# Expert products of a routed layer: two tiles per transpose, hidden product in half-array tiles, bias at evacuation, weights loaded ahead

## The chip, the cores and the metric

The kernel runs on one core of a Trainium2 chip. The metric is device time in microseconds, median of three executions; 1156.44 us before the change (1150.08 to 1157.53). A profile is one more execution, with its own time. The core has TensorE (PE; its weight loads are listed as PEld), VectorE (DVE), ScalarE (ACT), GpSimd (POOL) and SyncE (SP), which here only issues DMAs. They run at the same time and wait for each other through semaphores.

## The reference

Three blocks, each adding to h of shape 32 x 64 x 64: a four-layer Fourier operator on 32 channels, linear attention with 16 heads over h taken as rows of 64 numbers, and a layer of 64 experts of which each token uses two. The change is in the last one:

```python
def _L0_ffn_ref(x, Wr, br, W1, b1, W2, b2):
    D_IN, D_HID, D_OUT = (64, 128, 64)
    N_EXPERTS, TOP_K = (64, 2)
    xf = x.reshape(-1, D)
    logits = xf @ Wr + br
    topk_logits, topk_idx = jax.lax.top_k(logits, TOP_K)
    gates = jax.nn.softmax(topk_logits, axis=1)
    combine = jnp.zeros((T, E), xf.dtype).at[jnp.arange(T)[:, None], topk_idx].add(gates)
    for e in range(E):
        h = jax.nn.relu(xf @ W1[e] + b1[e])
        y = h @ W2[e] + b2[e]
        out = out + combine[:, e:e + 1] * y
```

There are T = 2048 tokens of 64 numbers, all in fp32.

## The kernel before

The program is written by hand, engine by engine; each engine runs its own list in order, and `wait_ge` on a semaphore is all that orders them. The stages in time: the Fourier layers (to about 845 us), the result written to DRAM and read back as `res` (L337, L340), attention (small products at L1092 to L1135), routing (L1143 and a long VectorE part), then the experts.

**Slots.** Routing gives each of the 4096 (token, expert) pairs a row of the DRAM tensor `slots_x`, 96 tiles of 128 rows (`SLOT_TILES`): one tile per expert first, and up to 32 more, whose expert numbers VectorE computes and writes as `texp`. SyncE reads the 32 numbers into registers (L361, 32 times a register operation and a range check). GpSimd writes the tokens into their slots with 32 indirect DMAs (L412, `scattered`), and after the expert phase collects the results from `slots_y` with 32 more (L428). VectorE then weighs and adds them, and SyncE writes the output (L381).

**Expert phase.** 24 groups (`GROUPS`) of four tiles. For a group, `s` being its place among four:
- SyncE loads the tokens, 512 rows of 64, to `xg` (L355, 128 KB, four buffers) once the transposes of four groups before are done, and then, behind a wait for the outputs of an earlier group (`yg_full`), the weights of a group to `wt` (four buffers): one DMA of 384 KB for the first 16 groups (L351), four of 96 KB with addresses from registers for the last 8 (L346). A weight row holds W2 (64 columns) and W1 (128 columns); row 64 of the W1 part is b1.
- TensorE transposes each tile (L1163, four of 128x64 into 64x128), ScalarE copies all four to `xgt` (L522; row 64 of `xgt` is a constant 1, rows 65 to 127 are 0).
- TensorE forms the hidden units (L1173, four products over 128 rows), ScalarE applies relu in one instruction (L526) to `hid`.
- TensorE forms the outputs (L1181, four products, 64 columns each), VectorE copies them to `yg` (L855, two buffers), GpSimd writes them to `slots_y` (L417).

TensorE's order in iteration g is: transposes of group g+2, hidden of g+1, outputs of g. An fp32 product is two instructions in the trace, an fp32 transpose one. Loops are real loops (`Fori`) of four groups, with the ends written out.

The prediction also speaks of two products of the Fourier layers: L1008 (128 rows, 512 columns, full array) and L1028 (`rows`: products over 64 rows, alternating between array rows 0 to 63 and 64 to 127 and between two banks).

Of the kernel before, what the change touches and what calls it, by code (L numbers as in the profile page):

```python
# [77 lines left out]
def vit_tower(nc, x, lift_w, fw, w_w, scales, q_w, q_b, W_qkv, b_qkv, kln_w, kln_b, vln_w, vln_b,  # L78
              W_proj, b_proj, Wr, br, wexp, b2, c_tri, c_pid, c_fxs, c_fyw, c_txs, c_tyx, c_ident, c_avg, c_grid, c_mask, c_iota,
# [6 lines left out]
    with ctx:  # L86
# [75 lines left out]
        wt = wflat[:, 0:3072].rearrange("p (s k n) -> p s k n", s=4, k=4)  # L162
# [63 lines left out]
        wd_in = [sem(f"wd_in{s}") for s in range(4)]  # L226
        wt_in, xg_in = [sem(f"wt_in{s}") for s in range(4)], [sem(f"xg_in{s}") for s in range(4)]
        yg_out = [sem("yg_out0"), sem("yg_out1")]
        xg_turned, xgt_ready, hid_full, hid_ready = sem("xg_turned"), sem("xgt_ready"), sem("hid_full"), sem("hid_ready")
        yg_full, yg_ready = sem("yg_full"), sem("yg_ready")  # L230
# [17 lines left out]
        def _(sp):  # L248
# [95 lines left out]
            def weights(s, es):  # L344
                for k in range(4):
                    sp.dma_start(wt[:, s, k, :], wexp[bass.ds(es[k], 1), :, :].rearrange("e p n -> (e p) n")).then_inc(wd_in[s], 16)  # L346

            def first_weights(i, s):

                e = bass.ds(i * 16 + s * 4, 4)  # L350
                sp.dma_start(wt[:, s], wexp[e, :, :].rearrange("e p n -> p e n")).then_inc(wt_in[s], 16)  # L351

            def tokens(i, s):
                rows = slots_x[bass.ds((i * 4 + s) * 512, 512), :].rearrange("(k p) n -> p k n", k=4)
                sp.dma_start(xg[:, s, :].rearrange("p (k n) -> p k n", k=4), rows).then_inc(xg_in[s], 16)  # L355

            for s in range(4):
                first_weights(0, s)
# [4 lines left out]
                                                          max_val=EXPERTS - 1)[1]  # L363
            sp.wait_ge(scattered, 32 * 16)
            for s in range(4):
                tokens(0, s)
            with sp.Fori(1, EXPERTS // 16) as i:
                for s in range(4):
# [4 lines left out]
            for i in range(EXPERTS // 16, GROUPS // 4):  # L373
                for s in range(4):
                    sp.wait_ge(xg_turned, i * 4 + s - 3)
                    tokens(i, s)
                    sp.wait_ge(yg_full, i * 4 + s - 2)
                    weights(s, es[(i * 4 + s) * 4 - EXPERTS:][:4])
# [7 lines left out]
        def _(pool):  # L386
# [8 lines left out]
            for h in range(2):  # L395
# [5 lines left out]
            fills = ((xt[64:65, :], 1.0), (rt[64:65, :], 1.0), (ones_m[:, :], 1.0), (xgt[64:128, :, :], 0.0),  # L401
                     (xgt[64:65, :, :], 1.0), (run[0][:, 0:64], 0.0), (run[1][:, 0:64], 0.0), (before[:, 0:64], 0.0))
# [12 lines left out]
            def send(i, s):  # L415
                pool.wait_ge(yg_ready, i * 4 + s + 3)
                pool.dma_start(slots_y[bass.ds((i * 4 + s) * 512, 512), :].rearrange("(k p) n -> p k n", k=4),  # L417
                               yg[:, s % 2, :].rearrange("p (k n) -> p k n", k=4)).then_inc(yg_out[s % 2], 16)

            with pool.Fori(0, GROUPS // 4) as i:  # L420
                for s in range(4):
                    send(i, s)
            for s in range(2):
                pool.wait_ge(yg_out[s], GROUPS // 2 * 16)
# [8 lines left out]
        def _(act):  # L433
# [86 lines left out]
            def turned(i, s):  # L520
                act.wait_ge(xg_turned, i * 4 + s + 1)
                act.activation(xgt[0:64, s % 2, :], PA[s % 2][0:64, :], ACT.Copy).then_inc(xgt_ready, 1)  # L522

            def units(i, s):
                act.wait_ge(hid_full, i * 4 + s + 1)
                act.activation(hid[:, s % 2, :], PB[s % 2][:, :], ACT.Relu).then_inc(hid_ready, 1)  # L526

            def group(i, s, last):
                if s < 2 or not last:

                    act.wait_ge(hid_full, i * 4 + s + 1)
                    turned(i + (s + 2) // 4, (s + 2) % 4)
                if s < 3 or not last:
                    act.wait_ge(yg_full, i * 4 + s + 1)
                    units(i + (s + 1) // 4, (s + 1) % 4)

            turned(0, 0)
            turned(0, 1)
            units(0, 0)
            with act.Fori(0, GROUPS // 4 - 1) as i:  # L540
                for s in range(4):
                    group(i, s, False)
            for s in range(4):
                group(GROUPS // 4 - 1, s, True)

        @block.vector
        def _(dve):
# [303 lines left out]
            def outputs(i, s, wait=True):  # L851
                dve.wait_ge(yg_full, i * 4 + s + 2)
                if wait:
                    dve.wait_ge(yg_out[s % 2], i * 32 + (s // 2) * 16)
# [423 lines left out]
```

## Time and profile before

| | us |
|---|---|
| median of 3 runs | 1156.44 |
| profiled execution, time | 1158.15 |
| its span | 1156.5 |
| TensorE busy in the span | 795.2 (69%) |
| VectorE busy | 621.9 (54%) |
| ScalarE busy | 380.8 (33%) |
| GpSimd busy | 90.6 (8%) |

Busy time counts the work of an engine, not its waiting, branching or DMA issuing. "Idle before" an instruction is the engine's pause ahead of it, with what ended the pause. The chain of waits follows the last instruction back to what released it, again and again. A windows row gives, for one stretch, the busy us (and instructions) of PE, PEld, DVE, ACT and POOL, then the granted TensorE clock (1.00 is 2.4 GHz, 0.50 is 1.2 GHz), the share in which the 16 DMA engines were busy, and GB/s. Names: `big` and `pool` are the two large SBUF areas, `banks` is PSUM; 64*128 ahead of a shape is the part of the array used (rows*columns).

### The profile page before, as it was taken

The page shows a single profiled execution, that of the slowest core. Times are in us where ns is not written, and L with a number is a line of the kernel's source. Part 1 is how long each engine was busy: PE and PEld are TensorE (multiplying, and loading weights), DVE is VectorE, ACT ScalarE, POOL GpSimd, SP SyncE. Part 2 cuts the span into 40 slices and gives each one's busy share as a digit, 9 for nine tenths or more (in the row PEclk, how much of TensorE's full clock was granted, in tenths as well). Part 3 has the DMA queues.
Part 4 walks back from the last instruction along what each step waited for, and adds up shares of the span by engine and source line. Part 5 has one row for each costly group of instructions (what it writes and reads, how often), then busy time and mean ns, then how long its engine had stood idle before and what let it go on. Part 6 is the DMA issues. An engine that isn't in the chain of part 4 may idle for free.

```text
span 1156.5 us, 22158 instructions
## 1 busy us (share of the span) xinstructions
PE 795.2 (69%) x9913; PEld 470.9 (41%) x9914; DVE 621.9 (54%) x726; ACT 380.8 (33%) x504; POOL 90.6 (8%) x107
## 2 busy tenths in 40 slices
PE   5879994676899756679995666799960663019730
PEld 3546761114555411255552114455510562019730
DVE  1356657974666489556655894666521646501111
ACT  0313448601333493113336902233340301004300
POOL 1000000000000000000000000000001000552265
PEclk7557675787999978879997787899985655559965
DMA  7100001013000000310000003000003000018811
GB/s 256 57 9 9 6 3 55 1 56 112 1 1 2 1 1 1 111 57 1 2 1 1 1 1 112 1 2 1 1 14 90 1 1 0 17 43 235 221 31 37
DMA packets 43014, 44.89 MB, mean 39 GB/s; under 512 B 21757, under 2 KB 37546, under 8 KB 42666
## 3 DMA queue, kind: packets, MB, share of 16 engines
q1 hardware_dynamic: 39434, 35.11, 10.1%
q0 software_dynamic: 3488, 8.39, 2.3%
q8 instruction: 77, 1.26, 0.4%
q14 instruction: 15, 0.12, 0.0%
HBM read 35.10 MB, written 8.39 MB: 38 GB/s over the span
## 4 chain that ended last, share of the span: by engine, by line
PE 64%; DVE 18%; issue 5%; POOL 5%; DMA 4%; ACT 1%; SPq 1%; POOLq 0%; DVEq 0%
PE banks L1008 15%; PE banks L1028 14%; PE banks L927 6%; DVE pool L571 5%; PE banks L942 5%; PE banks L999 5%; PE banks L1017 3%; DVE pool L562 3%; POOL slots_x L412 3%; DVE pool L613 3%; POOL big L428 2%; PE banks L983 2%; PE banks L1173 2%; PE banks L966 2%; PE banks L1085 1%
## 5 line engine op out<-in xcount | busy, mean ns | idle before, releaser
L455 ACT ACTIVATE big<-banks,cur 128x512 f32<-128x512 f32 x256 | 161.4, 684 | 329.0 <-PE banks L1028 328.7
L619 DVE BATCH_NORM_STATS2 pool<-big 128x6 f32<-128x512 f32 x256 | 162.7, 678 | 170.2 <-ACT big L455 170.0
L1008 PE MATMUL banks<-big,cur 128*128 128x512 f32 x384 | 194.4, 630 | 0.0
L1028 PEld LDWEIGHTS banks<-tyx,pool 64*128 64x128 f32 x2048 | 141.6, 212 | 99.9 <-issue 69.2
L1028 PE MATMUL banks<-tyx,pool 64*128 64x128 f32 x2048 | 164.4, 310 | 12.6 <-DVE pool L613 12.6
L927 PE MATMUL banks<-pool,fyw 32*32 32x512 f32 x1536 | 83.2, 900 | 86.6 <-DVE pool L571 63.5
L613 DVE STREAM_TRANSPOSE pool<-banks 128x2048 f32<-128x2048 f32 x32 | 117.2, 3661 | 19.2 <-PE banks L999 19.2
L562 DVE STREAM_TRANSPOSE pool<-big 128x1024 f32<-128x1024 f32 x96 | 112.3, 1238 | 19.1 <-PE banks L927 13.7
L440 ACT ACTIVATE big<-big,bn 128x1024 f32<-128x1024 f32 x96 | 109.0, 1226 | 0.0
L1008 PEld LDWEIGHTS banks<-big,cur 128*128 128x128 f32 x384 | 67.0, 195 | 63.2 <-issue 54.7
L448 ACT ACTIVATE pool<-pool 32x768 f32<-32x768 f32 x48 | 40.3, 840 | 145.9 <-DMA pool<-in_L_tok_fw 145.0
L927 PEld LDWEIGHTS banks<-pool,fyw 32*32 32x32 f32 x1536 | 24.3, 125 | 138.2 <-issue 113.2
L406 POOL MEMSET big<- 128x64 f32 (+4 forms) x8 | 6.2, 771 | 859.5 <-ACT pool L489 859.1
L942 PE MATMUL banks<-pool,fxs 64*64 64x384 f32 x384 | 68.1, 834 | 7.6 <-DVEq L575 7.6
L571 DVE STREAM_TRANSPOSE pool<-banks 128x1024 f32<-128x1024 f32 x48 | 57.0, 1228 | 15.9 <-PE banks L942 15.3
L999 PE MATMUL banks<-pool,txs 32*64 32x192 f32 x2048 | 56.5, 360 | 12.8 <-DVE pool L613 9.3
L855 DVE COPY big<-banks 128x256 f32<-128x256 f32 x24 | 10.2, 426 | 94.6 <-PE banks L1181 62.5
L1163 PE MATMUL banks<-ident,pool 128*64 128x128 f32 x96 | 15.7, 292 | 59.6 <-DMA pool<-slots_x 53.5
L601 DVE STREAM_TRANSPOSE pool<-banks 128x2048 f32<-128x2048 f32 x12 | 27.3, 2302 | 47.2 <-PE banks L966 37.6
L999 PEld LDWEIGHTS banks<-pool,txs 32*64 32x64 f32 x2048 | 42.6, 145 | 23.5 <-DVE pool L613 12.4
L522 ACT ACTIVATE big<-banks 64x512 f32<-64x512 f32 x24 | 14.2, 592 | 88.8 <-PE banks L1163 88.8
L1017 PE MATMUL banks<-pool,big 7*128 7x512 f32 x128 | 41.3, 799 | 0.4 <-DMA pool<-const_grid 0.4
(164 smaller groups left out, 688.2 us busy)
## 6 DMA issues: line engine op xcount, KB each, us to landing
pool<-in_L_tok_fw SPq DMA_DIRECT2D x24, 768.0 KB, 5.4
pool<-in_L_ffn_W SPq DMA_DIRECT2D x16, 384.0 KB, 4.1
slots_x<-big POOLq DMA_DIRECT2D x2, 1536.0 KB, 7.7
pool<-slots_x SPq DMA_DIRECT2D x24, 128.0 KB, 3.6
slots_y<-big POOLq DMA_DIRECT2D x24, 128.0 KB, 3.3
pool<-in_L_ffn_W SPq DMA_DIRECT2D x32, 96.0 KB, 2.6
pool<-in_x SPq DMA_DIRECT2D x64, 8.0 KB
big<-in_x SPq DMA_DIRECT2D x4, 128.0 KB, 3.1
```

The lines of the kernel that those rows point to most:

```text
L440: act.activation(v, v, ACT.Relu, bias=bn[:, 9:10], scale=bn[:, 8:9]).then_inc(v_ready, 1)
L455: act.activation(dst, P[c % 2].rearrange("p (h n) -> p h n", h=2), ACT.Identity, bias=cur[:, 128:129]).then_inc(free, 1)
L562: dve.transpose(vt[:, (2 * j + i // 2) % 3, o:o + 1024], big[:, j, i * 1024:(i + 1) * 1024]).then_inc(vt_ready, 1)
L571: dve.transpose(dx[:, q:q + 2].rearrange("p q c f -> p (q c) f"), P[:, :].rearrange("p (q x c) -> p q c x", q=2, c=16)).then_inc(free, 1)
L613: dve.transpose(dst, src).then_inc(z_free, 1)
L619: dve.bn_stats(stats[:, (2 * p + a) * NC + c, :], src).then_inc(stat_done, 1)
L927: last = pe.matmul((PA + PB)[q][m, :], fyw[r, h * 32:(h + 1) * 32], src[r, h, :, c], start=(h == 0), stop=(h == 1))
L942: last = pe.matmul(P[c][k * 64:(k + 1) * 64, 0:384], fxs[m, r * 64:(r + 1) * 64], src, start=(r == 0), stop=(r == 1))
L999: last = pe.matmul(o, txs[m, r * 128 + t * 64:r * 128 + t * 64 + 64], ysp[m, :, r, h * 16:(h + 1) * 16, j * 4:j * 4 + 4], start=(r == 0), ...
L1008: pe.matmul(P[c % 2][:, :], cur[:, 0:128], src, start=True, stop=False)
L1017: pe.matmul((PC, PD)[a][b][:, :], lmix[r, :], pix[r, c // 4, (c % 4) * 256:(c % 4) * 256 + 512], start=True, stop=False)
L1028: last = pe.matmul(o, zt[m, p % 2, c * 4 + k, :], tyx[m, :], start=False, stop=(k == 3))
```

## The change

- All weights live in SBUF. W2, W1 and b1 of the 64 experts come in five DMAs (4.2 MB) as soon as the area they go to is free (`pixels_sent`). The 32 further tiles get two DMAs each (128x65: W2 and b1; 64x128: W1) right after the expert numbers are read, ahead of the first token load on SyncE.
- One transpose of 128x128 turns two tiles: tile k even lands in rows 0 to 63, odd in rows 64 to 127. `xgt` has no rows of constants any more.
- The hidden product of a tile runs over 64 rows, alternating between array halves and between two banks; bank pairs PB and PD take turns by group.
- b1 is added at evacuation: ScalarE does tiles 0 and 2 (relu with bias), VectorE tiles 1 and 3 (add, max), each as one instruction per tile.
- `yg` and `yg_out` have four buffers. All loops of the phase are written out.

```diff
-        xgt = tail(1024).rearrange("p (s n) -> p s n", s=2)
+        xgt = tail(512).rearrange("p (s n) -> p s n", s=2)
-        yg = tail(512).rearrange("p (s n) -> p s n", s=2)
+        yg = tail(1024).rearrange("p (s n) -> p s n", s=4)
...
+            sp.wait_ge(pixels_sent, 64)
+            for n in range(4):
+                sp.dma_start(pool_[:, 9216 + n * 2048:11264 + n * 2048], w_first[:, n * 2048:(n + 1) * 2048]).then_inc(first_sent, 16)
+            sp.dma_start(b1_first, w_first[:, 8192:8256]).then_inc(first_sent, 16)
...
+            for n in range(SLOT_TILES - EXPERTS):
+                r, e = slice((n % 2) * 64, (n % 2 + 1) * 64), bass.ds(es[n], 1)
+                sp.dma_start(w12[:, n, :], w_two[e, :, :].rearrange("e p n -> (e p) n")).then_inc(wd_in[n // 4], 16)
+                sp.dma_start(w1_all[EXPERTS // 2 + n // 2][r, :], w_one[e, :, :].rearrange("e p n -> (e p) n")).then_inc(wd_in[n // 4], 16)
             sp.wait_ge(scattered, 32 * 16)
-            for s in range(4):
-                tokens(0, s)
-            with sp.Fori(1, EXPERTS // 16) as i:
-                for s in range(4):
-                    sp.wait_ge(xg_turned, i * 4 + s - 3)
-                    tokens(i, s)
-                    sp.wait_ge(yg_full, i * 4 + s - 2)
-                    first_weights(i, s)
...
+            for g in range(GROUPS):
+                if g > 3:
+                    sp.wait_ge(xg_turned, g - 3)
+                tokens(g)
...
+            def turned(g):
+                act.wait_ge(xg_turned, g + 1)
+                if g > 1:
+                    act.wait_ge(hid_full, g - 1)
+                act.activation(xgt[:, g % 2, :], PA[g % 2][:, 0:256], ACT.Copy).then_inc(xgt_ready, 1)
+
+            def units(g):
+                act.wait_ge(hid_full, g + 1)
+                if g > 1:
+                    act.wait_ge(yg_full, g - 1)
+                for k in (0, 2):
+                    done = act.activation(hid[:, g % 2, k * 128:(k + 1) * 128], (PB, PD)[g % 2][0][:, k * 64:k * 64 + 128],
+                                          ACT.Relu, bias=b1_all[4 * g + k])
+                done.then_inc(hid_ready, 1)
...
+                for k in (1, 3):
+                    done = dve.tensor_scalar(hid[:, g % 2, k * 128:(k + 1) * 128], (PB, PD)[g % 2][1][:, k * 64 - 64:k * 64 + 64],
+                                             b1_all[4 * g + k], 0.0, ALU.add, ALU.max)
+                done.then_inc(odd_ready, 1)
...
+            def turn(g):
+                pe.wait_ge(xg_in[g % 4], g // 4 * 16 + 16)
+                if g > 1:
+                    pe.wait_ge(xgt_ready, g - 1)
+                for k in range(2):
+                    last = pe.transpose(PA[g % 2][:, k * 128:(k + 1) * 128], xg[:, g % 4, k * 128:(k + 1) * 128], ident[:, :])
+                last.then_inc(xg_turned, 1)
...
                 for k in range(4):
-                    last = pe.matmul(PB[s % 2][:, k * 128:(k + 1) * 128], wt[:, s, k, 64:192],
-                                     xgt[:, s % 2, k * 128:(k + 1) * 128], start=True, stop=True)
+                    r, o = slice((k % 2) * 64, (k % 2 + 1) * 64), slice(k // 2 * 128, (k // 2 + 1) * 128)
+                    last = pe.matmul((PB, PD)[g % 2][k % 2][:, o], w1_all[2 * g + k // 2][r, :], xgt[r, g % 2, o], start=True,
+                                     stop=True)
+                last.then_inc(hid_full, 1)
```

TensorE, one group of the loop before (after the first iteration's branch):

```order
840 L1163 MATMUL banks<-ident,pool 64x128 [waits xgt_ready,xg_in3]
841 L1163 MATMUL banks<-ident,pool 64x128 x3
842 L1171 REGISTER_ALU [waits wt_in2,hid_ready]
843 L1173 MATMUL banks<-big,pool 128x128 [waits xgt_ready]
844 L1173 MATMUL banks<-big,pool 128x128 x3
845 L1181 MATMUL banks<-pool,big 128x64 [waits yg_ready,hid_ready]
846 L1181 MATMUL banks<-pool,big 128x64 x3
```

and the same place in the changed kernel, where L1165 is the transpose, L1177 the hidden product and L1187 the output product:

```order
842 L1165 MATMUL banks<-ident,pool 128x128 [waits xgt_ready,xg_in0]
843 L1165 MATMUL banks<-ident,pool 128x128
844 L1177 MATMUL banks<-big,pool 128x128 [waits odd_ready,hid_ready,xgt_ready]
845 L1177 MATMUL banks<-big,pool 128x128 x3
846 L1187 MATMUL banks<-pool,big 128x64 [waits yg_ready,odd_ready,hid_ready]
847 L1187 MATMUL banks<-pool,big 128x64 x3
```

Two transposes stand where four did, there is no wait for weights, and both products wait for two engines (`hid_ready` from ScalarE, `odd_ready` from VectorE).

SyncE before, between the expert numbers and the loop:

```order
116 L361 TENSOR_LOAD texp [waits texp_ready]
117 L361 ISA x64
118 L355 DMA pool<-slots_x 128x4x64 [waits scattered]
119 L355 DMA pool<-slots_x 128x4x64 x3
120 L367 UNCONDITIONAL_BRANCH
121 L367 ISA
122 L355 ISA [waits xg_turned]
123 L355 DMA pool<-slots_x 128x4x64
124 L371 REGISTER_ALU
125 L351 ISA [waits yg_full]
126 L351 DMA pool<-in_L_ffn_W 128x4x192
```

and in the changed kernel, the first rows of that place and its end (64 loads lie between the numbers and the first tokens):

```order
118 L360 TENSOR_LOAD texp [waits texp_ready]
119 L360 ISA x64
120 L365 ISA
121 L365 DMA pool<-in_w_two 128x65
122 L366 ISA
123 L366 DMA pool<-in_L_ffn_W 64x128
124 L365 ISA
...
246 L366 ISA
247 L366 DMA pool<-in_L_ffn_W 64x128
248 L357 DMA pool<-slots_x 128x4x64 [waits scattered]
249 L357 DMA pool<-slots_x 128x4x64 x3
250 L357 DMA pool<-slots_x 128x4x64 [waits xg_turned] x20
```

The weight loads of the loop have moved ahead of the wait for `scattered`.

## Rows read from the trace of the kernel before

**Rows 1.** windows: stretch, length, PE, PEld, DVE, ACT, POOL busy (instructions), clock, DMA share, GB/s
```profile
1005.00:1034.00 29.00, 0.00 (x0) 0.00 (x0) 0.00 (x0) 0.00 (x0) 21.06 (x22) 0.50 0.07 26
...
1041.00:1082.00 41.00, 36.20 (x322) 35.24 (x322) 6.69 (x16) 19.04 (x32) 11.33 (x15) 1.00 0.89 241
...
1085.50:1103.00 17.50, 14.10 (x124) 13.59 (x122) 2.97 (x7) 6.55 (x11) 4.51 (x6) 1.00 0.59 158
```

**Rows 2.** chain of waits: start us, us, what
```profile
1033.95 2.30 DMA pool<-slots_x
1036.38 1.89 PE banks L1163 x8
...
1104.61 2.43 DMA slots_y<-big
1107.88 0.99 POOL big L428
```

**Rows 3.** groups, 1033 to 1108: columns as on the page, part 5
```profile
L526 ACT ACTIVATE big<-banks 128x512 f32<-128x512 f32 x24 | 14.4, 598 | 10.9 <-PE banks L1173 10.9
...
L855 DVE COPY big<-banks 128x256 f32<-128x256 f32 x24 | 10.2, 426 | 94.6 <-PE banks L1181 62.5 <-DMA slots_y<-big 32.1
```

**Rows 4.** timeline of TensorE: start, length, engine, line, operands, count
```profile
1042.71 0.60 PE L1163 MATMUL banks<-ident,pool 128*64 128x128 f32 x4
1043.15 1.06 PE L1173 MATMUL banks<-big,pool 128*128 128x128 f32 x8
1044.04 1.00 PE L1181 MATMUL banks<-pool,big 128*128 128x64 f32 x8
1044.88 0.60 PE L1163 MATMUL banks<-ident,pool 128*64 128x128 f32 x4
...
1101.77 0.72 PE L1181 MATMUL banks<-pool,big 128*128 128x64 f32 x5
```

**Rows 5.** line L355 (token loads), and TensorE after a late one
```profile
DMA to landing us min/median/max: 2.1/3.6/5.2
...
1081.51 0.60 PE L1163 MATMUL banks<-ident,pool 128*64 128x128 f32 x4 [2.19 <-issue]
1081.94 1.82 PE L1173 MATMUL banks<-big,pool 128*128 128x128 f32 x8
```

**Rows 6.** SyncE: line L361, a wait (us, times, longest), timeline
```profile
L361 SPq SEQ_ASSERT  x32: 18/18/37, 996.9 to 1005.1; - x32
...
SPq L355 <- DMA slots_x<-big,slot: 28.8, 1, 28.8
...
1071.67 1.90 SPq L346 DMA_DIRECT2D pool<-in_L_ffn_W  x4
```

**Rows 7.** timeline of TensorE: full and half-array products in turn
```profile
817.62 1.13 PE L1008 MATMUL banks<-big,cur 128*128 128x512 f32 x2
...
818.59 0.59 PE L1008 MATMUL banks<-big,cur 128*128 128x512 f32 x1
...
819.02 0.59 PE L1008 MATMUL banks<-big,cur 128*128 128x512 f32 x1
...
819.54 1.16 PE L1028 MATMUL banks<-tyx,pool 64*128 64x128 f32 x16
820.63 0.70 PE L1008 MATMUL banks<-big,cur 128*128 128x512 f32 x1
```

**Rows 8.** groups, 860 to 1000: small instructions
```profile
L494 ACT ACTIVATE big<-big 128x16 f32<-128x16 f32 x2 | 0.4, 216 | 37.0 <-DVEq L727 37.0
...
L805 DVE TENSOR_TENSOR big<-big,banks 128x64 f32<-128x64 f32 x16 | 3.5, 220 | 1.9 <-PE banks L1153 1.4
```

**Rows 9.** windows elsewhere: TensorE busy, and its granted clock
```profile
157.00:164.00 7.00, 7.00 (x44) 4.86 (x42) 2.57 (x4) 2.61 (x5) 0.00 (x0) 0.50 0.01 2
920.00:940.00 20.00, 19.10 (x180) 18.79 (x178) 9.14 (x12) 0.00 (x0) 0.00 (x0) 0.50 0.00 1
815.00:838.00 23.00, 23.00 (x150) 12.34 (x150) 10.29 (x16) 9.84 (x16) 0.00 (x0) 1.00 0.00 1
```

More of the change, by code:

```diff
@@ L546, in _ @@
+            units(0)
+            for g in range(GROUPS):
+                if g + 2 < GROUPS:
+                    turned(g + 2)
+                if g + 1 < GROUPS:
+                    if (g + 1) * 4 >= EXPERTS:
+                        act.wait_ge(wd_in[g + 1 - EXPERTS // 4], 128)
+                    units(g + 1)
         @block.vector
         def _(dve):
-            for s, n in ((a_free, 2), (b_free, 2), (c_free, 2), (d_free, 2), (v_free, 4),
-                         (yg_ready, 2), (hid_ready, 1), (yg_full, 1)):
+            for s, n in ((a_free, 2), (b_free, 2), (c_free, 2), (d_free, 2), (v_free, 4)):
@@ L1177, in outputs @@
-            def outputs(i, s):
-                pe.wait_ge(hid_ready, i * 4 + s + 2)
-                pe.wait_ge(yg_ready, i * 4 + s + 1)
-                for k in range(4):
-                    last = pe.matmul(PC[s % 2][:, k * 64:(k + 1) * 64], hid[:, s % 2, k * 128:(k + 1) * 128],
-                                     wt[:, s, k, 0:64], start=True, stop=True)
-                last.then_inc(yg_full, 1)
-            def group(i, s, further=False, last=False):
-                if s < 2 or not last:
-                    pe.wait_ge(xgt_ready, i * 4 + s + 1)
-                    turn(i + (s + 2) // 4, (s + 2) % 4)
-                if s < 3 or not last:
-                    pe.wait_ge(hid_ready, i * 4 + s + 1)
-                    hidden(i + (s + 1) // 4, (s + 1) % 4, further)
-                outputs(i, s)
@@ L1193, in _ @@
[L1193 to L1205 removed]
+            def turn(g):
+                pe.wait_ge(xg_in[g % 4], g // 4 * 16 + 16)
+                if g > 1:
+                    pe.wait_ge(xgt_ready, g - 1)
+                for k in range(2):
+                    last = pe.transpose(PA[g % 2][:, k * 128:(k + 1) * 128], xg[:, g % 4, k * 128:(k + 1) * 128], ident[:, :])
+                last.then_inc(xg_turned, 1)
@@ new lines, in outputs @@
+            def outputs(g):
+                pe.wait_ge(hid_ready, g + 1)
+                pe.wait_ge(odd_ready, g + 1)
+                if g > 1:
+                    pe.wait_ge(yg_ready, g - 1)
+                for k in range(4):
+                    last = pe.matmul(PC[g % 2][:, k * 64:(k + 1) * 64], hid[:, g % 2, k * 128:(k + 1) * 128], w2_all[4 * g + k],
+                                     start=True, stop=True)
+                last.then_inc(yg_full, 1)
+            pe.wait_ge(first_sent, 80)
@@ L1207, in _ @@
+            turn(0)
+            turn(1)
+            hidden(0)
+            for g in range(GROUPS):
+                if g + 2 < GROUPS:
+                    turn(g + 2)
+                if g + 1 < GROUPS:
+                    hidden(g + 1)
+                outputs(g)
             pe.wait_ge(comb_ready, 1)
-            pe.wait_ge(yg_ready, GROUPS + 2)
+            pe.wait_ge(yg_ready, GROUPS)
             tokens_to_columns(comb, PB + PC, ct_full)
```

151 lines of the change are left out of this document (57 added, 94 removed).

## The prediction

> **What bounds the kernel now.** I read the page first, for the order of the stages, then the windows of the last 160 us, then the chain of waits, then the groups and the timeline of the expert phase. The profiled execution took 1158.15 us for a span of 1156.5, so 1.65 lie outside the span. The median of the three runs is 1156.44; the profiled one lies 1.7 above it. Everything up to about 1034 us is a chain that the edits do not shorten: Fourier layers, attention, routing, and then the 32 indirect writes of GpSimd (1005 to 1034 is GpSimd alone, 21.06 us busy) [rows 1]. Expert work starts when the last of these writes has landed: SyncE issues the first token load at 1033.95, that load lands 2.30 later, and the first transposes run at 1036.38. It ends when the last result is in DRAM: issued at 1104.61, landed 2.43 later, first indirect read at 1107.88 [rows 2]. From there 32 serial reads of GpSimd follow, which the change leaves alone. So the change is worth what it does to one interval, 1033.95 to 1107.88. There are 24 groups of four tiles in it.
>
> In that interval TensorE is the main engine: 36.20 of 41 us busy between 1041 and 1082, 14.10 of 17.5 between 1085.5 and 1103 [rows 1]. ScalarE has two instructions a group of about 0.6 us (598 ns for the hidden units), VectorE one of 426 [rows 3]. An undisturbed group is TensorE back to back: transposes start at 1042.71, the hidden products at 1043.15, the outputs at 1044.04, the next transposes at 1044.88. Start to start that is 0.44 + 0.89 + 0.84 = 2.17 us [rows 4]. The interval from 1042.71 to the end of the last output product (1101.77 + 0.72 = 1102.49, [rows 4]) is 59.8 us; 22 full groups and the two last parts at 2.17 would be about 51. The missing 9 us are waits for tokens and a stretch at half clock: token loads take 2.1 to 5.2 us to land while the DMA engines are 0.89 busy, and after one of 5.2 us TensorE stood still for 2.19 and its clock then fell: the hidden block after it took 1.82 in place of 1.06 [rows 1, 4, 5].
>
> **The change part by part.** (1) Weights. The sixteen 384 KB loads and 32 loads of 96 KB leave the loop. The first 64 experts come as 4.2 MB after the residual loads, 100 us before use, with nothing else for SyncE to do until the expert numbers are there; I cost them at 0 because attention reads no DRAM then. Without that cover they would cost their transfer, about 4.2 MB at the loop's 241 GB/s = 17 us [rows 1]. (2) The other 32 tiles' weights become 64 small loads with addresses from registers, and they stand on SyncE's queue ahead of the first token load. SyncE has read the last of the 32 expert numbers at 1005.1, and before the change it then waits 28.8 us for the scatter. That wait is the only cover. Four such loads took 1.90 us from the first's start to the last's end, the last lasting about 0.33, so one every (1.90 - 0.33) / 3 = 0.52 us. 64 x 0.52 = 33.3, 1005.1 + 33.3 = 1038.4: the first token load goes out about 4.4 us late [rows 6]. Bounds: the gap vanishes if an issue of a smaller load costs under 0.45 (64 x 0.45 = 28.8), and 0.6 each would make it 9.6 late. I take the row, since it is the same kind of load. So the first transpose moves from 1036.4 to 1040.8 (1036.38 + 4.4).
>
> (3) Transposes. Two 128x128 take the place of four of 64 columns. Four took 0.44, 0.11 each; the 128-column weight load inside the output product also passes every 0.11 (0.89 us for eight). I take 2 x 0.11 = 0.22; upper bound 0.44, if a wider one costs twice [rows 4].
>
> (4) Hidden product. Four products of 64 rows, alternating between the two halves of the array. The inverse transform does just this at L1028: eight such products, 16 records, 819.54 to 820.63, 1.09 us beside 0.89 for four full ones [rows 7]. The same rows show what changing between full and half tiles costs. Full 512-column records follow each other at 0.43 (818.16, being 817.62 + 1.13 - 0.59, then 818.59 and 819.02), but the first one needs 0.54, and from the last to the first half tile it is 0.52. So entering half mode costs 0.09, and the first weights of the new mode are not loaded ahead, 0.11 more each way. The eight products themselves then take seven more steps of about 0.11 and one stream: for four products that is 0.09 + 0.21 + 3 x 0.11 = 0.63. The return costs the output block 0.1 of drain and 0.11 of unhidden load; the output's own 0.84 gives 1.03. A period is 0.22 + 0.63 + 1.03 = 1.88 us in place of 2.17. Lower bound: no switching cost, 0.22 + 0.55 + 0.84 = 1.61; upper: wide transposes double, 2.10.
> The Trainium skill says the same of the switch (TensorEngine Tiling (Array Packing), Key Properties: "Changing tiling mode (not just tile) drains the TensorE"), and its Theoretical Speedup table gives up to 2x for half-array tiles. By the table alone the period would be 1.61; with the drain, as the rows have it, 1.88. The trace agrees with the drain.
>
> (5) Evacuation. The bias moves from a row of ones into the evacuation, so it costs an instruction per tile: ScalarE one of 128x256 and two of 128x128, VectorE two of 128x128 and its copy. ScalarE needs 216 ns for 16 columns and 598 for 512, so about 0.77 ns a column: 0.40 + 2 x 0.30 = 1.0 us. VectorE needs 220 ns for 64 columns and 426 for 256: 2 x 0.29 + 0.43 = 1.01 us [rows 3, 8]. Both lie under 1.88, and the hidden units of a group are wanted only after another output block, transposes and hidden block (1.9 us later), so I cost them at 0. What is queued behind: VectorE's units stand ahead of the copy of the previous outputs, which TensorE wants two groups later.
>
> (6) Four result buffers, and tokens no longer behind weights on SyncE. VectorE's waits for result DMAs and TensorE's for tokens go; a buffer now has 4 x 1.88 = 7.5 us against at most 5.2 of landing. The DMA bytes per group fall from 640 to 256 KB. GpSimd's 0.75 us a group stay hidden.
>
> **The sum**, against the profiled execution. First transpose 1040.8. From there to the fourth group's transposes it was 6.3 us; a little less work at half clock, I take 5.8: 1046.6. 21 periods of 1.88 = 39.5: 1086.1. Then hidden and outputs (1.66) and the last outputs (0.9): 1088.6, where it was 1102.5. The copy (0.43), 0.7 to GpSimd's issue and 3.27 from issue to the first indirect read (1107.88 - 1104.61) give 1093.1. Gain 14.8 us, of which 4.4 were already paid to the queue: 1158.15 - 14.8 = 1143.4. Against the median, 1.7 lower: 1142, 1.3% faster.
>
> **The rivals.**
> A. Cheaper than the rows: no switching cost (22 x 0.27 = 6 us less) or loads that issue fast enough to hide (4.4 less). 1132 to 1138. Against it: both prices are read from equal instructions.
> B. The chain through evacuation sets the pace. TensorE waits for two engines now, and at the start of each block for three semaphores. If the period stays 2.17, 22 x 0.29 = 6.4 us more: 1148.5; at 2.4, 1153.5. For it: VectorE's share of a group doubles. Against it: 1.0 of 1.88.
> The Trainium skill warns of it (TensorEngine Tiling (Array Packing), PSUM Bottleneck: after tiling the copy out of PSUM may become the bottleneck, to be spread over ScalarE and VectorE).
> C. Slower: the clock. All of the period is at 1.00 now, but TensorE was 19.10 of 20 us busy from 920 to 940 with attention's small products at 0.50, and 7.00 of 7 from 157 to 164 with L1028 beside a seven-row product, also 0.50. Against it, L1028 beside a full product stays at 1.00 for 23 us [rows 9], and the output block is unchanged. If the whole expert phase ran at half clock (the hidden block of 1081.94 took 1.7 times its usual length [rows 5]), 22 periods would cost up to 1.88 more each: 1142 + 41 = 1183. It decides from a mean period of 2.55 (14.8 / 22 = 0.67 more), that is with about a third of the phase at half clock.
> D. The edits do not do what they say: tokens stay late although the weights are gone, so the pace stays at 2.7 and the late queue is lost on top: 1160. Against it: landing was 2.3 when the engines were idle [rows 2].
>
> **How the numbers follow.** This forecast (1137 to 1147) 0.50, A 0.18, B 0.18, C 0.10, D 0.04. A measurement here can tell about 1% from no change: 1144.9 and 1168. Faster: A and three quarters of the forecast, 0.56. Within 1%: the rest of the forecast, B, D and the light third of C, 0.37. Slower: 0.07. The range 1133 to 1154 leaves out the far end of A, a little of B, and C and D.
>
> **What would show it.** SyncE's first token load at 1038.4 against 1033.95; half-tile hidden blocks of 0.6 and output blocks of 1.03, a period of 1.88; granted clock 1.00 from about 1045 on; no TensorE wait for tokens; last result landed near 1092. It would be wrong if the period is over 2.1 with a wait for ScalarE or VectorE ahead of it, if the clock falls inside the phase, or if the chain before 1005 has changed length by the 4.2 MB.

## The result, and the profile after

| | before | after |
|---|---|---|
| median, us (lowest to highest), four executions each | 1156.99 (1150.08 to 1158.91) | 1183.39 (1181.91 to 1190.49) |
| ratio, 95% interval | | 1.0255 (1.0216 to 1.0294) |
| profiled execution, its span | 1158.15, 1156.5 | 1183.45, 1181.7 |
| first token load issued | 1033.95 | 1042.15 |
| first transpose | 1036.38 | 1044.76 |
| first indirect read of `slots_y` | 1107.88 | 1132.71 |

The change made the kernel 2.6% slower. That is rival C, the clock, to which the prediction gave 0.10.

Windows of the kernel after (columns as in [rows 1]): the pause ahead of the expert phase, then its first 15 us, then three of its stretches.

```profile
1020.00:1044.00 24.00, 0.00 (x0) 0.00 (x0) 0.00 (x0) 0.00 (x0) 6.42 (x7) 0.50 0.27 66
1044.50:1060.00 15.50, 15.24 (x79) 12.15 (x80) 4.23 (x13) 5.31 (x16) 2.34 (x3) 0.50 0.39 89
1060.00:1080.00 20.00, 20.00 (x107) 16.89 (x106) 5.71 (x17) 5.56 (x17) 4.26 (x6) 0.50 0.31 73
1080.00:1100.00 20.00, 20.00 (x106) 16.67 (x104) 6.13 (x18) 5.69 (x17) 3.99 (x6) 0.50 0.34 80
1100.00:1120.00 20.00, 20.00 (x106) 17.00 (x106) 5.87 (x18) 6.08 (x18) 4.50 (x6) 0.50 0.25 60
```

TensorE is 20.00 of 20 us busy, where it was 36.20 of 41 before [rows 1]. The DMA share fell from 0.89 to about 0.3. But the granted clock is 0.50 (1.2 GHz) from the first group to the last, where before it was 1.00 (2.4 GHz) in most of the phase [rows 1]. VectorE and ScalarE are busy for less than a third of the time, so neither sets the pace.

Groups of the page of the kernel after (columns as in [rows 3]), with one of its DMA issues (last number: median us to landing), and then, from the waits, the one row in which TensorE waits for a DMA (us in total, times, longest):

```profile
L1165 PE MATMUL banks<-ident,pool 128*128 128x128 f32 x48 | 15.3, 424 | 64.8 <-DMA pool<-slots_x 64.8
L844 DVE TENSOR_SCALAR big<-banks,pool 128x128 f32<-128x128 f32 x48 | 14.7, 348 | 79.6 <-PE banks L1177 79.6
...
L1187 PE MATMUL banks<-pool,big 128*128 128x64 f32 x192 | 46.9, 428 | 0.0
L512 ACT ACTIVATE big<-banks 128x256 f32<-128x256 f32 x24 | 9.3, 386 | 112.3 <-PE banks L1165 112.3
...
pool<-slots_x SPq DMA_DIRECT2D x24, 128.0 KB, 2.2
```

```profile
PE banks L1165 <- DMA pool<-slots_x: 64.8, 1, 64.8
```

TensorE waits once for tokens, at the start, and never ahead of an output block; tokens land in 2.2 us where they took 3.6 [rows 5].

Timeline of the kernel after, one group: transposes, hidden products, outputs, and what ScalarE and VectorE do with the hidden units.

```profile
1061.13 0.63 PE L1165 MATMUL banks<-ident,pool 128*128 128x128 f32 x2
1061.69 1.23 PE L1177 MATMUL banks<-big,pool 64*128 64x128 f32 x8
1062.85 1.97 PE L1187 MATMUL banks<-pool,big 128*128 128x64 f32 x8
1062.97 0.63 ACT L519 ACTIVATE big<-banks,pool 128x128 f32<-128x128 f32 x2 [0.78 <-PE banks L1177]
1062.97 0.61 DVE L844 TENSOR_SCALAR big<-banks,pool 128x128 f32<-128x128 f32 x2 [1.17 <-PE banks L1177]
1064.61 0.64 PE L1165 MATMUL banks<-ident,pool 128*128 128x128 f32 x2
```

Start to start: 0.56 + 1.16 + 1.76 = 3.48 us, where it was 2.17 [rows 4]. The phase has 22 groups with all three blocks: 76.6 us.

SyncE's queue in the kernel after: the first of the 64 late weight loads (L365 and L366 in turn), one pair from the middle, the last, and the first token load (L357).

```profile
1000.80 0.36 SPq L365 DMA_DIRECT2D pool<-in_w_two  x1
...
1009.17 0.47 SPq L366 DMA_DIRECT2D pool<-in_L_ffn_W  x1
1009.83 0.45 SPq L365 DMA_DIRECT2D pool<-in_w_two  x1
1010.46 0.47 SPq L366 DMA_DIRECT2D pool<-in_L_ffn_W  x1
...
1041.63 0.47 SPq L366 DMA_DIRECT2D pool<-in_L_ffn_W  x1
1042.15 65.24 SPq L357 DMA_DIRECT2D pool<-slots_x  x24
```

A pair takes 1.29 us (1009.17 to 1010.46) and all 64 take 41.35 (1042.15 - 1000.80), 0.646 each, where the forecast had 0.52.

**A ruler for the experiments.** The chain ahead of the expert phase varies from execution to execution by some 20 us without any edit there: SyncE's read of `texp` starts at 994.52 in the profile before, at 990.02 after, and between 981 and 1003 in the runs below. I therefore compare the interval from that read to the first indirect read of `slots_y`. I call this interval the ruler. It holds all that the change touches in the last stage, and 48.5 to 49.0 us follow it in every profile. Before it is 1107.88 - 994.52 = 113.4 us, after 1132.71 - 990.02 = 142.7: 29.3 longer, where the medians differ by 26.4. Each ruler is one execution. Where a run has several, its median agrees with the ruler in sign, but not closely: 14.7 us shorter than before for e12 where the ruler says 19.5, and in the worst case (e8) 27.2 longer where it says 17.5. So differences of a few us between rulers need a second witness. Medians are over all executions, ratios over the fast ones alone.

### The profile page after: what moved, and what is told of

It is laid out like the page before. It is cut to its first block, busy times and chain, and to the rows that moved or that the text cites. A ratio compares the mean times of both kernels' runs of the same rounds, so it can differ in the third digit from the quotient of the medians.

```text
span 1181.7 us, 22009 instructions
## 1 busy us (share of the span) xinstructions
PE 813.9 (69%) x9865; PEld 480.7 (41%) x9866; DVE 635.9 (54%) x774; ACT 376.4 (32%) x528; POOL 89.2 (8%) x105
## 4 chain that ended last, share of the span: by engine, by line
PE 64%; DVE 19%; issue 5%; SPq 5%; DMA 3%; POOL 3%; ACT 1%; POOLq 0%; DVEq 0%
PE banks L1009 15%; PE banks L1029 13%; PE banks L928 6%; DVE pool L559 5%; PE banks L1000 5%; PE banks L943 4%; PE banks L1187 4%; DVE pool L550 4%; PE banks L1018 3%; POOL big L416 2%; DVE pool L601 2%; PE banks L1177 2%; PE banks L984 2%; PE banks L967 2%; SPq L366 1%
## 5 line engine op out<-in xcount | busy, mean ns | idle before, releaser
L398 POOL MEMSET big<- 128x64 f32 (+2 forms) x6 | 4.3, 710 | 855.1 <-ACT pool L477 854.8
L1000 PE MATMUL banks<-pool,txs 32*64 32x192 f32 x2048 | 55.5, 355 | 12.5 <-DVE pool L601 9.3
L1165 PE MATMUL banks<-ident,pool 128*128 128x128 f32 x48 | 15.3, 424 | 64.8 <-DMA pool<-slots_x 64.8
L844 DVE TENSOR_SCALAR big<-banks,pool 128x128 f32<-128x128 f32 x48 | 14.7, 348 | 79.6 <-PE banks L1177 79.6
L1187 PE MATMUL banks<-pool,big 128*128 128x64 f32 x192 | 46.9, 428 | 0.0
L512 ACT ACTIVATE big<-banks 128x256 f32<-128x256 f32 x24 | 9.3, 386 | 112.3 <-PE banks L1165 112.3
```

Source lines behind the costliest of these rows:

```text
L1000: last = pe.matmul(o, txs[m, r * 128 + t * 64:r * 128 + t * 64 + 64], ysp[m, :, r, h * 16:(h + 1) * 16, j * 4:j * 4 + 4], start=(r == 0), ...
L1187: last = pe.matmul(PC[g % 2][:, k * 64:(k + 1) * 64], hid[:, g % 2, k * 128:(k + 1) * 128], w2_all[4 * g + k], start=True, stop=True)
```

## The experiments

**Which part of the group keeps the clock down?** Two runs alter the hidden product of the kernel after and one that of the kernel before. In all three the hidden product is not that of the reference: e1 adds the products of two tiles, e2 forms the odd tiles' units from the even tiles' rows, e3 leaves out the bias row.

```diff
 e1 (after): all 128 rows in each product, two tiles' rows mixed
-                    r, o = slice((k % 2) * 64, (k % 2 + 1) * 64), slice(k // 2 * 128, (k // 2 + 1) * 128)
+                    r, o = slice(0, 128), slice(k // 2 * 128, (k // 2 + 1) * 128)
 e2 (after): always the upper half of the array, so tiles never overlap
+                    r, o = slice(0, 64), slice(k // 2 * 128, (k // 2 + 1) * 128)
 e3 (before): 64 rows in place of 128, nothing else; the bias row is left out
-                    last = pe.matmul(PB[s % 2][:, k * 128:(k + 1) * 128], wt[:, s, k, 64:192],
-                                     xgt[:, s % 2, k * 128:(k + 1) * 128], start=True, stop=True)
+                    last = pe.matmul(PB[s % 2][:, k * 128:(k + 1) * 128], wt[0:64, s, k, 64:192],
+                                     xgt[0:64, s % 2, k * 128:(k + 1) * 128], start=True, stop=True)
```

> The changed kernel with one edit: each hidden product runs over all 128 rows of its weight pair and token pair (so it adds two tiles' products; a changed computation, the count of instructions is the same). Theory R (the clock stays at 1.2 GHz because half of the array's rows do the hidden product, or because two halves share one stream time): the clock rises to 1.00 in the expert phase, the hidden block takes 0.89 us as before, the period is 0.22 + 0.89 + 0.84 = 1.95 and the kernel gains (3.48 - 1.95) x 22 = 34 us on the changed one: about 1150. Theory T (the start of the phase is too sparse, so that the clock never rises): still 0.50, period near 3.9 us, about 1192.

> The changed kernel with one edit: all four hidden products use rows 0 to 63 (so the odd tiles are computed from the even tiles' data; a changed computation, the count of instructions is the same). They can no longer run side by side, so the array streams for twice as long, with half of its rows. Theory R1 (rows in use decide): clock stays 0.50, period 3.48 + 0.43 x 2 - about 0.0 = 4.2 us, about 1200. Theory S (share of time in which something streams decides): it rises to 1.00 and the period is about 0.22 + 0.2 + 0.89 + 1.03 = 2.3, about 1157.

> The kernel before with one edit: its hidden product runs over rows 0 to 63 only (bias row left out; everything else as it was). Theory R1 (rows in use decide): the clock falls to 0.50 in the expert phase, a group costs about twice 2.17 to 2.5, and the kernel is some 35 to 50 us slower than before. Theory S (streaming time decides): the clock stays 1.00, only mode switches are added (0.2 to 0.4 us a group, 5 to 9 us).

Each is one execution (before beside them: 1153.14): 1156.54, 1212.72 and 1214.20 us. The ruler gives 109.1, 163.1 and 160.5. Windows of e1:

```profile
1051.76:1056.00 4.24, 4.17 (x18) 3.60 (x19) 0.61 (x2) 1.67 (x5) 0.00 (x0) 0.50 0.56 125
1056.10:1066.00 9.90, 9.90 (x92) 9.90 (x92) 5.18 (x15) 5.00 (x15) 3.09 (x4) 1.00 0.51 118
```

Window of e3:

```profile
1060.00:1080.00 20.00, 20.00 (x87) 17.27 (x86) 1.70 (x4) 4.89 (x9) 3.58 (x5) 0.50 0.53 141
```

e1 keeps every other part of the change, and its clock rises 4.3 us after the first transpose. e3 keeps every part of the kernel before but the number of rows. Before, the clock rose at 1041.1; in e3 it stays at 0.50 with TensorE busy without a gap. So it is the 64-row products that keep it down, not the other edits and not the alternation of halves: e2, which never alternates, stays at 0.50 too. (In all runs a 64-row product also brings a change from full to half tiles and back with it. No run has the one without the other, so which of the two counts stays open.) e2 also prices what running two half tiles at once brings: its hidden block takes 2.00 us where the kernel after needs 1.16, both at 0.50.

**What does the queue cost?** e4 issues 40 late loads ahead of the tokens and the other 24 behind the tokens of groups 4 to 15.

```diff
-            for n in range(SLOT_TILES - EXPERTS):
+            def late(n):
...
+            for n in range(20):
+                late(n)
...
                 tokens(g)
+                if 3 < g < 16:
+                    late(16 + g)
```

> The changed kernel with the 64 late weight loads split: 40 ahead of the first token load, 24 two at a time behind the token loads of groups 4 to 15. The first token load should go out when the scatter has landed (about 12.6 us earlier than at 1042.15, as the scatter landed near 1029.5), the clock stays at 0.50 and the period at 3.48: about 12 us less than the changed kernel, 1171. If the 64 loads did not set the start, nothing moves.

1163.60 us. The ruler gives 130.2, 12.5 less than the kernel after; the clock stays at 0.50 and the period at 3.49. The first token goes out 39.4 us behind the read of `texp`, as in the kernel before (1033.95 - 994.52), where the kernel after took 52.1.

**Can the half-array group hold a clock that is already up?** e5 is e4 with eight full-array products of 512 columns, whose results nobody reads, between the scatter and the first transposes. e6 puts two small full-array products into each group instead.

```diff
 e5
+            pe.wait_ge(scattered, 32 * 16)
+            for n in range(8):
+                pe.matmul(PA[1][:, :], ident[:, :], kv[:, 0:512], start=True, stop=True)
             turn(0)
 e6, in outputs(g)
+                for n in range(2):
+                    pe.matmul(PC[g % 2][:, 256:384], ident[:, :], kv[:, 0:128], start=True, stop=True)
```

> The kernel with the split weight loads (e4_tokens_first) plus eight full-array fp32 products of 512 columns (filler, result unused) on TensorE once the scatter has landed, just ahead of the first transposes. They take about 10 us (four at 1.7 us, then 0.86) and raise the clock; the first transposes come about 5 us later. Theory T (only the rise is missing, a clock once up is held): clock 1.00 through the phase, period 1.88, about 1163.6 + 5 - 22 x 1.6 = 1133. Theory R (the half-array group itself is too little to hold the clock): the clock falls back to 0.50 within a few groups, period 3.48, about 1163.6 + 5 - 3 = 1166.

> e4_tokens_first plus two full-array fp32 products of 128 columns (filler, result unused) ahead of each group's output products: the half-array hidden products stay. Theory R, as a share over the group: the full rows' share rises from (0.22 + 0.84) / 1.88 to (0.22 + 0.43 + 0.84) / 2.3, the clock rises to 1.00 and the period is about 2.3: 1163.6 - 22 x (3.48 - 2.3) = 1138. If it is the half mode as such that keeps the clock down, whatever stands beside it: clock 0.50, period 3.48 + 0.86 = 4.3, about 1182.

e5: 1139.68 us (before beside it: 1151.74), ruler 99.4, although the filler itself delays the first transposes by 6.3 us (8.9 instead of 2.6 behind the first token load). Windows of e5:

```profile
1029.50:1033.00 3.50, 3.50 (x4) 1.49 (x5) 0.00 (x0) 0.00 (x0) 0.00 (x0) 0.50 0.68 155
1034.00:1038.00 4.00, 4.00 (x11) 1.81 (x10) 0.00 (x0) 0.00 (x0) 0.00 (x0) 1.00 0.00 0
1040.00:1060.00 20.00, 20.00 (x191) 16.83 (x191) 10.98 (x32) 11.02 (x33) 6.92 (x10) 1.00 0.67 161
1060.00:1080.00 20.00, 20.00 (x191) 17.11 (x190) 10.99 (x32) 10.75 (x32) 8.18 (x11) 1.00 0.57 136
```

The half-array group that does not raise the clock holds it at 1.00 for the whole phase. The level depends on where the clock stood when the phase began. e6 shows the other way: with the two added full-array products the group does raise the clock, but only after 40 us at 0.50 with a period of 4.33; then it runs at 1.00 with 2.35; 1158.78 us in all, ruler 121.1.

**The same product without half tiles.** e7 is e4 with `xgt` spread over 128 rows: the two tiles' tokens stand in their own halves and the other half is zero, so that a full-array product with both tiles' weights gives the right units. ScalarE's copy becomes two instructions.

```diff
-                    last = pe.matmul((PB, PD)[g % 2][k % 2][:, o], w1_all[2 * g + k // 2][r, :], xgt[r, g % 2, o], start=True,
+                    last = pe.matmul((PB, PD)[g % 2][k % 2][:, o], w1_all[2 * g + k // 2][:, :], xgt[:, g % 2, k * 128:(k + 1) * 128], start=True,
```

> e4_tokens_first, but the hidden product of each tile runs over all 128 rows: its weights are the stacked pair, its tokens stand in one half of the rows and zeros in the other (written once); ScalarE copies the two halves of a transposed pair in two instructions. No half-array product is left. Theory R: clock 1.00, period 0.22 + 0.89 + 0.84 = 1.95 to 1.96 (as in e1_full_rows, 1.96 measured) if ScalarE keeps up (2 x 0.39 + 0.63 = 1.4 us a group), start as early as in e4_tokens_first: expert interval 17 us shorter than before, so about 1140 beside 1157 (ratio 0.985). If zeros don't count for the clock: 0.50 and about 1180.

1141.90 us (1136.35 to 1150.23), ratio 0.9892 (0.9818 to 0.9966); ruler 97.4. Windows of e7:

```profile
1044.50:1050.50 6.00, 5.62 (x26) 4.97 (x25) 1.00 (x4) 3.18 (x10) 0.00 (x0) 0.50 0.44 99
1051.00:1070.00 19.00, 19.00 (x178) 19.00 (x176) 9.76 (x28) 13.28 (x38) 7.23 (x10) 1.00 0.69 161
```

The clock rises by itself, 6.3 us after the first transpose. Zeros in half of the rows do not stop it.

**Warming up during the scatter, when TensorE has nothing to do.** The same filler behind `slot_ready` lies beside GpSimd's scatter. With 41 of them (56 ahead of the late queue of the kernel after) it ended 4 to 5 us before the first transpose.

```diff
+            pe.wait_ge(slot_ready, 2)
+            for n in range(41):
+                pe.matmul(PA[1][:, :], ident[:, :], kv[:, 0:512], start=True, stop=True)
             turn(0)
```

e8 is this on e4, e9 on the kernel after (56), e10 on the kernel before, e11 on e7.

> e4_tokens_first plus 41 full-array fp32 products of 512 columns (filler, result unused) on TensorE in the time in which it otherwise waits for the scatter; sized to end when the first tokens land, so that nothing is delayed. If a clock that is up when the phase begins is held by the half-array groups (as e5_warm_start showed once): clock 1.00, period 1.90; the interval from reading the expert numbers to the first indirect read is 99.4 (e5) less e5's delay of 6.5, 92.9, against 113.4 before: about 20 us faster than before, ratio 0.982. If e5 was luck of one execution: several executions with the clock at 0.50 and 1160 or more.

> The changed kernel as it is, with one addition: 56 such filler products until its late tokens land. Nothing else. If the clock at the start is the whole of the loss but for the queue: interval 92.9 + 12.6 (late tokens) = 105.5 against 142.7 for the changed kernel and 113.4 before, so about 8 us faster than before, ratio 0.993, and 37 us faster than the changed kernel. If the half-array groups cannot hold the clock: near 1183.

> The kernel before with 41 such filler products ahead of its first transposes and nothing else. Its groups raise the clock themselves 4.7 us after the start, so a warm start is worth half of that: 2 to 4 us, ratio 0.997. A gain of 10 us or more would say that the gain of e8 is not due to the changed expert phase.

> e7_zero_halves plus the 41 filler products. Its phase began cold for 6.3 us, so a warm start is worth about 3 us: interval 97.4 - 3 = 94, ratio 0.984, 1 to 2 us behind e8 by its longer period (1.96 against 1.90).

| | filler ends before the first transpose | ratio to before | ruler | clock in the phase |
|---|---|---|---|---|
| e8 | 3.84 us | 1.0226 (1.0176 to 1.0277) | 130.9 | falls at 1043.5, stays 0.50 |
| e9 | 4.93 | 1.0304 (1.0244 to 1.0363) | 142.8 | falls at 1039.9, stays 0.50 |
| e10 | 5.08 | 1.0019 (0.9982 to 1.0055) | 114.4 | falls at 1032.4, up at 1039.3 |
| e11 | 4.69 | 0.9903 (0.9861 to 0.9944) | 97.2 | falls at 1030.1, up at 1037.0 |

TensorE in e8, the filler and the first groups:

```profile
1000.68 38.05 PE L1198 MATMUL banks<-big,ident 128*128 128x512 f32 x82 [9.94 <-DVE slot L830]
1042.58 0.41 PE L1170 MATMUL banks<-ident,pool 128*128 128x128 f32 x2 [3.84 <-DMA pool<-slots_x]
...
1043.68 1.23 PE L1182 MATMUL banks<-big,pool 64*128 64x128 f32 x8
```

The clock was lost behind the pause in all four; in e8 it was still 1.00 in the first transposes and fell 0.9 us later. The full-array phases regained it and the half-array ones did not. e10 also excludes that filler helps in itself: the kernel before gains nothing from it. No run starts the kernel before with a clock that is held up to its first tokens.

**Warming up without the pause.** With the filler just long enough to meet the first tokens: e12 is e8 with 47 products, e13 the kernel after with 62, e14 is e7 with 47, and e15 is e3 with 47 (so its hidden product is the altered one of e3).

> e8_warm_early with 47 filler products instead of 41: in e8 they ended 3.8 us before the first transposes and the clock fell at the start of the phase. Six more take 5.1 us at full clock and end at or just after the arrival of the first tokens. If a clock that is up is held by half-array groups: 1.00 through the phase in every execution, period 1.90, interval 93 to 94, about 20 us faster than before, ratio 0.983. If e5 was luck of one execution: a spread from 1133 to 1180 over the executions. If they cannot hold it: all near 1163 to 1180.

> The changed kernel with 62 filler products (e9 had 56, which ended 4.9 us before its first transposes). If the state of the clock at the start is the whole of the loss but for the late tokens: interval 93 + 12.6 = 106 against 142.7 for the changed kernel and 113.4 before; about 7 us faster than before, ratio 0.994. Otherwise near 1183.

> e7_zero_halves (full-array hidden products) with 47 filler products. It raises the clock by itself, so the filler saves only its cold start: interval 97.3 - 3 = 94, ratio 0.985.

> e3_before_64_rows (the kernel before with its hidden product over 64 rows, the bias row left out) with 47 filler products ahead of the phase. e3 stayed at 0.50 from a cold start (1214). If holding the clock takes less than raising it for this group too: clock 1.00 and about 1158 to 1165 (switches between full and half array, 0.4 us a group, on top of before). If its waits for tokens let the clock fall, it stays down: between 1165 and 1214, with the fall behind a pause of TensorE.

| | median, us (before beside them 1152.18) | ratio to before | ruler |
|---|---|---|---|
| e12 | 1137.51 | 0.9883 (0.9834 to 0.9932) | 93.9 |
| e13 | 1145.64 | 0.9949 (0.9917 to 0.9982) | 106.0 |
| e14 | 1136.36 | 0.9891 (0.9832 to 0.9951) | 96.1 |
| e15, one execution | 1166.76 | | 122.4 |

TensorE in e13, from the filler into the first groups:

```profile
990.39 55.28 PE L1193 MATMUL banks<-big,ident 128*128 128x512 f32 x124 [9.94 <-DVE slot L825]
1045.51 0.64 PE L1165 MATMUL banks<-ident,pool 128*128 128x128 f32 x4
...
1049.03 0.39 PE L1165 MATMUL banks<-ident,pool 128*128 128x128 f32 x2
1049.35 0.71 PE L1177 MATMUL banks<-big,pool 64*128 64x128 f32 x8
1049.99 1.10 PE L1187 MATMUL banks<-pool,big 128*128 128x64 f32 x8
1050.94 0.39 PE L1165 MATMUL banks<-ident,pool 128*128 128x128 f32 x2
```

Windows of e13:

```profile
1046.00:1070.00 24.00, 23.72 (x227) 19.98 (x225) 12.62 (x37) 13.31 (x40) 8.34 (x11) 1.00 0.58 134
1070.00:1095.00 25.00, 23.70 (x222) 20.24 (x221) 14.22 (x39) 10.75 (x32) 9.75 (x13) 1.00 0.46 108
```

e13 is the whole change plus a clock that is up, and it is 0.5% faster than before where the change alone was 2.6% slower. It was no luck of one execution: the mean granted clock of the whole kernel was 0.801 to 0.814 in the ten executions of e13 and 0.765 to 0.792 in the four of e9, which differs from it by six filler products and the pause; 0.800 to 0.814 in the six of e12 and 0.757 to 0.770 in the six of e8. Its period is 0.32 + 0.64 + 0.95 = 1.91 us.

e15 shows both sides in one run. Its 64-row products hold the clock for some 50 us (a period of 2.56), then a pause comes. TensorE in e15 there:

```profile
1088.11 0.60 PE L1163 MATMUL banks<-ident,pool 128*64 128x128 f32 x4 [1.78 <-issue]
1088.64 1.52 PE L1173 MATMUL banks<-big,pool 64*128 64x128 f32 x8
1090.09 1.97 PE L1181 MATMUL banks<-pool,big 128*128 128x64 f32 x8
```

Windows of e15, ahead of the pause and behind it:

```profile
1060.00:1080.00 20.00, 19.59 (x151) 16.86 (x149) 3.32 (x8) 8.93 (x15) 5.85 (x8) 1.00 0.94 247
...
1090.00:1110.00 20.00, 20.00 (x85) 17.53 (x85) 1.70 (x4) 4.77 (x8) 3.01 (x4) 0.50 0.37 93
```

After a pause of 1.78 us the clock fell at 1089.3 and did not rise again in 20.00 us of unbroken work. The kernel before had such a pause, of 2.19 us, with a fall behind it [rows 5], and its full-array work soon brought the clock back: 1.00 is its mean over 1085.5 to 1103 [rows 1]. That stretch holds a pause of 1.86 us (ahead of the transposes at 1097.35) without a fall, so the length of a pause alone does not decide.

## Why the prediction was wrong

The step that failed is the weighing of rival C, in its words "L1028 beside a full product stays at 1.00 for 23 us [rows 9], and the output block is unchanged", and with it "granted clock 1.00 from about 1045 on". L1028 at 1.00 shows that half-array products can **hold** a clock that is up. It says nothing of whether they can **raise** one, and this phase begins at 0.50, behind 29 us in which TensorE does nothing ([rows 1], the first row). The output block is unchanged, but alone it is not enough (e2, e3, e4). The evidence for C stood in the same group: attention's small products, 19.10 of 20 us busy at 0.50 [rows 9]. I gave it 0.10, and the clock was the largest part of the loss.

The trace of before itself shows how little one stretch at 1.00 says. The 7 us at 0.50 with L1028 beside a seven-row product [rows 9] come right behind this stretch of much the same products:

```profile
143.00:157.00 14.00, 14.00 (x186) 9.48 (x184) 10.90 (x13) 6.89 (x13) 0.00 (x0) 0.99 0.02 6
```

There the clock was up and fell at 157.0 with TensorE busy without a gap. So half-array products do not hold a clock whatever stands beside them: beside full-array products (L1008, and the transposes and outputs of e5, e12 and e13) it stayed up, beside seven-row ones it lasted 14 us.

The Trainium skill (TensorE: Matmul & The Clock Gate, Part 1: The HAM clock gate) puts the rule as "the default state is throttled, and activity releases the throttle". The trace agrees that the phase starts at 0.50. It also shows two stretches in which TensorE was busy without a gap and the clock differed: 20.00 of 20 us at 0.50 after, 9.90 of 9.90 at 1.00 in e1.

Point by point:

- **The size of C** was given as up to +41 us, a doubled period in 22 groups. Measured: 142.7 - 106.0 = 36.7, from e13. The period does not quite double, 3.48 against 1.91 (22 x 1.57 = 34.5); the rest lies in the first and last blocks, outside these groups. e12 against e4, both with the early tokens, gives 130.2 - 93.9 = 36.3 once more. That the time named for C, 1183, is the one measured is partly luck: the clock cost less (36.7 in place of 41) and the queue more (12.7 in place of 4.4) than it assumed.
- **Term (2), the queue**, was mis-sized: 0.52 a load forecast, 0.646 measured. The row used was four loads in 1.90 us [rows 6], another shape (96 KB) in a short burst. In the run of 64 the DMA instruction itself takes 0.45 or 0.47 in place of 0.33. Whether the length of the run or the shape of the loads makes it dearer is not shown: the second of the 64 already took 0.56, and in e4, where the late loads stand in pairs between token loads, L366 still takes 0.47 but L365 0.36 or 0.37. The first token load was late by 52.1 - 39.4 = 12.7 us and not 4.4; e4 recovered 12.5. My bounds (0.45 to 0.6 a load) missed it too. The trace of before held a nearer row, in SyncE's long run of constant loads at its start. With the 0.19 between two loads of [rows 6] its 0.43 would have made 0.62 a load (an estimate):

```profile
24.54 0.42 SPq L301 DMA_DIRECT2D fxs<-const_fxs  x1
25.00 0.43 SPq L301 DMA_DIRECT2D fyw<-const_fyw  x1
25.48 0.43 SPq L301 DMA_DIRECT2D txs<-const_txs  x1
```

- **Terms (3) and (4), the group at 2.4 GHz**: forecast 0.22 + 0.63 + 1.03 = 1.88, measured in e13 0.32 + 0.64 + 0.95 = 1.91. The total holds to 0.03. The parts shifted: 0.10 of entering half tiles falls on the transposes ahead of them, and the way back cost the output block 0.11 (0.84 in the full-array e7) and not 0.19. The working has two slips: 0.84 + 0.10 + 0.11 is 1.05 and not 1.03, and the 0.11 "each way" is missing from the 0.63 on the way in; e13's 0.64 has no room for it.
- **The sum** with these two corrections: forecast gain 14.8, less the 8.3 that the queue cost more (12.7 - 4.4), is 6.5. e13's ruler is 113.4 - 106.0 = 7.4 shorter than before. But e13 starts its phase at full clock, which the forecast did not assume: from the first to the fourth group's transposes it takes 1049.03 - 1045.51 = 3.5 us, where 5.8 were counted. Like for like that is 8.8 against 7.4. So what was costed of TensorE, evacuation and tokens held within 1.4 us; the clock and the queue did not. (The 9 us of waits in the prediction's second paragraph should be 11.6: from 1042.71 on there are 21 full groups and not 22. The sum counts 21.)
- **Term (5), evacuation (rival B)**: ScalarE 0.39 + 0.63 = 1.02 a group (forecast 1.0), VectorE 0.61 + 0.42 = 1.03 (forecast 1.01), both hidden. TensorE is 20.00 of 20 busy in e5 at full clock as well. B did not come.
- **Term (6), tokens (rival D)**: the waits for tokens went, as the row of the waits shows.
- **Rival A** did not come: the switching cost is there, and the loads got dearer, not cheaper.

What stood in the way of the expected gain is thus: +36.7 us for the clock, +12.1 for the queue (106.0 - 93.9, e13 against e12), against 19.5 that the new phase saves with its clock up from the start (113.4 - 93.9). 36.7 + 12.1 - 19.5 = 29.3, the difference of the rulers. The medians put the queue at 8.1 (1145.64 - 1137.51) and the saving at 14.7; the order of the three is the same.

e12 and e14 are faster than the kernel before by 1.2 and 1.1%; so is e7, by 1.1% without any filler. At 2.4 GHz the half tiles themselves are worth little: a period of 1.91 us against 1.96 for e7's full-array version, which raises its clock by itself and does not depend on how the filler meets the tokens. I would ship e7.

## What to carry to other kernels

Before replacing full-array products by half-array ones, ask at what clock the stretch begins and which instruction in it would raise the clock; a profile row at 1.00 is evidence for the stretch it stands in only if that stretch began as yours will. If it begins at 0.50, keep the full array (zeros in the unused rows will do) or bring the clock up in idle time and leave no pause behind it. And price a long run of DMA issues from a long run of the trace; here a burst of four gave a price that was a fifth too low.

## What the runs showed of the hardware

- Which of the two levels a group runs at can depend on what came before. The same half-array groups ran at 0.50 for the 82 us of their phase (after) and at 1.00 for the 46 us of it in e13, and in e5 and e12 likewise, depending on the clock at their start. With full-array products in their place the clock rose by itself, 4.3 us (e1) and 6.3 us (e7) after the first transpose. Why is not shown: the runs vary what the products use of the array, and no record says what the throttle counts.
- Behind pauses of 3.8 to 5.1 us the clock fell four times of four (e8 to e11). Behind shorter ones it fell at times: after 1.78 us (e15) and 2.19 (before), but not after 1.86 (before).
- SyncE's plain DMA instruction took 0.33 to 0.35 us in the fours of L346 (before) and 0.36 or 0.37 for L365 behind a token load (e4), but mostly 0.42 to 0.47 in long runs (before, after). Between two of them lie 0.18 or 0.19 us where the address comes from a register (after), 0.04 where it is fixed (before).
- Going to half tiles and back cost 0.10 us on the transposes ahead and 0.11 on the output block behind at 2.4 GHz (e13 against e7). Against the prediction's sum without any switch, 1.61, an estimate, it is 1.91: 0.30 us a group.
